# Waits for landed gathers in three gather passes of a graph network kernel

**Profiler page.** One profiled execution on the slowest core, in us unless ns is written; L12 is line 12 of the kernel. 1 busy time (PEld: TensorE's weight loads), 2 busy tenths in 40 slices (PEclk: granted clock), 3 DMA queues, 4 the chain that ended last, 5 costly groups with the idle time before them and its releaser, 6 DMA issues. The chain is left out here.

```text
span 4103.9 us, 55376 instructions
## 1 busy us (share of the span) xinstructions
PE 2916.8 (71%) x12689; PEld 2057.4 (50%) x12689; DVE 2731.5 (67%) x6373; ACT 1904.7 (46%) x5697; POOL 2424.5 (59%) x2206
## 2 busy tenths in 40 slices
PE   4555555266677795566766587888888778888886
PEld 3333333134444463344444355666666366666665
DVE  3334433577777755355555659988888489888895
ACT  3344444211111133222323436888877258888883
POOL 5666665366666301666666027888886078888880
PEclk7666667588888897677667799999999899999998
DMA  5655444366666522344444268999998589999993
GB/s 161 133 143 136 134 133 104 121 189 196 198 205 190 162 80 78 106 114 111 115 112 111 41 179 206 225 224 222 224 224 180 171 191 224 225 223 225 227 211 109
DMA packets 363216, 673.17 MB, mean 164 GB/s; under 512 B 65028, under 2 KB 167413, under 8 KB 362910
## 3 DMA queue, kind: packets, MB, share of 16 engines
q0 software_dynamic: 160896, 403.63, 43.7%
q1 hardware_dynamic: 197902, 262.18, 19.6%
q10 hardware_dynamic: 4112, 3.83, 0.3%
HBM read 579.68 MB, written 89.74 MB: 163 GB/s over the span
## 5 line engine op out<-in xcount | busy, mean ns | idle before, releaser
L1971 POOL DMA_INDIRECT t_kv<-kv_tab,srcT x440 | 707.4, 1608 | 434.3 <-ACT t_kv L2131 307.0
L1539 POOL DMA_INDIRECT grow<-h_tab,srcT x440 | 415.8, 945 | 283.3 <-issue 102.1
L575 POOL DMA_INDIRECT grow<-h_tab,srcT x440 | 419.8, 954 | 246.7 <-issue 117.9
L951 POOL DMA_INDIRECT grow<-x_tab,srcU x416 | 393.2, 945 | 245.8 <-issue 108.3
L1967 POOL DMA_INDIRECT t_kv<-kv_tab,srcT x440 | 458.2, 1041 | 134.0 <-issue 127.3
L2205 PE MATMUL bank<-we,t_aT 128*128 128x256 f32 x1760 | 452.4, 395 | 30.0 <-DMA t_aT<-attrT_tab 24.1
L1086 PE MATMUL bank<-grow,oh 128*128 128x272 f32 x832 | 325.2, 498 | 197.6 <-DVE acc L1004 105.8
L2186 ACT ACTIVATE t_kv<-t_kv 128x64 f32<-128x64 f32 x1696 | 445.0, 333 | 0.0
L754 PE MATMUL bank<-grow,oh 128*128 128x258 f32 x440 | 208.8, 576 | 291.1 <-DVE acc L648 167.8
L2217 PE MATMUL bank<-H,t_ohT 128*128 x2640 | 371.0, 277 | 24.9 <-DVE H L2071 14.2
L2205 PEld LDWEIGHTS bank<-we,t_aT 128*128 128x128 f32 x1760 | 339.0, 199 | 80.6 <-DMA t_aT<-attrT_tab 25.4
(11 more groups left out here) (427 smaller groups left out, 6107.0 us busy)
## 6 DMA issues: line engine op xcount, KB each, us to landing
t_aT<-attrT_tab SPq DMA_DIRECT2D x110, 512.0 KB
H<-in_edge_attr SPq DMA_DIRECT2D x440, 64.0 KB
attrT_tab<-H SPq DMA_DIRECT2D x55, 512.0 KB
t_ohT<-place_tab SPq DMA_DIRECT2D x110, 256.0 KB
H<-lo_tab SPq DMA_DIRECT2D x55, 256.0 KB
grow<-h_tab,srcT POOLq DMA_INDIRECT x880
place_tab<-H SPq DMA_DIRECT2D x55, 256.0 KB
wbig<-place_tab SPq DMA_DIRECT2D x55, 256.0 KB
```

The source lines that it names most:

```text
L575: nc.gpsimd.indirect_dma_start(out=grow[:, t % RA, :], out_offset=None, in_=h_tab, in_offset=bass.IndirectOffsetOnAxis(ap=srcT[:, t:t + 1] ...
L951: nc.gpsimd.indirect_dma_start(out=grow[:, t % RA, 0:F], out_offset=None, in_=x_tab, in_offset=bass.IndirectOffsetOnAxis(ap=srcU[:, t:t + ...
L1539: nc.gpsimd.indirect_dma_start(out=grow[:, t % R2, :], out_offset=None, in_=h2_tab, in_offset=bass.IndirectOffsetOnAxis(ap=srcT[:, t:t + 1 ...
L1971: nc.gpsimd.indirect_dma_start(out=kv[:, u, :], out_offset=None, in_=kv_tab, in_offset=row, compute_op=ALU.add).then_inc(g_ready[u], 16)
```

**Old kernel.**

| | us |
|---|---|
| time, median of 3 runs | 3823.48 |
| lowest and highest run | 3821.44, 3827.70 |
| span of the profiled execution | 4103.9 |
| GpSimd busy in it | 2424.5 (59%) |
| TensorE busy | 2916.8 (71%) |
| VectorE busy | 2731.5 (67%) |
| ScalarE busy | 1904.7 (46%) |

**Reference program.**

```python
# layer 0, one of two heads
e = jnp.exp(-jax.nn.leaky_relu(s_l[src] + s_r[dst], negative_slope=0.2))
row_sum = jax.ops.segment_sum(e, src, num_segments=N)
h_prime = jax.ops.segment_sum(e[:, None] * h[dst], src, num_segments=N)
out = jax.nn.elu(h_prime / row_sum[:, None])
# layer 1
msg = h[edge_src] + relvectors[edge_rel]
red = jax.ops.segment_sum(msg, edge_dst, num_segments=h.shape[0])
# layer 2: softmax of scores by target, then
agg = jax.ops.segment_sum(h_src * attn_weights[:, None], tgt, num_segments=N)
# layer 3: two transformer convolutions with edge attributes
```

**Change tried.** Ahead of every fourth gather of the three phases (but the first), GpSimd waits until the gather before it has landed. The gathers of `attend` are as before.

```diff
+LANDED = 4
 ...
+        def landed_before(pool, t, ring):
+
+            if t % LANDED == 0 and t:
+                pool.wait_ge(g_ready[(t - 1) % ring], gathered(t - 1, ring))
+
 ...
                         for t in range(ET):
+                            landed_before(pool, t, RA)
                             if t >= RA:
                                 pool.wait_ge(products, pairs_behind(t - RA))
 ...
                         for t in range(EU):
+                            landed_before(pool, t, RA)
                             if t >= RA:
                                 pool.wait_ge(products, t - RA + 1)
 ...
                         for t in range(ET):
+                            landed_before(pool, t, R2)
                             if t >= R2:
                                 pool.wait_ge(products, t - R2 + 1)
```

**Forecast.** The prediction took GpSimd to become the limit of all three passes: 1.25 us more for each of 324 groups of four gathers, 405 us, added to 3823 us gives 4228 us, with a range of 4070 to 4440 us.

**After the run.** Slower: a run takes 16.2% more time than it did.

| | before | after |
|---|---|---|
| time, median, us | 3822.82 | 4442.81 |
| lowest and highest run, us | 3821.44, 3827.70 | 4440.64, 4446.75 |
| span of the profiled execution, us | 4103.9 | 4440.4 |

The kernel became slower by 620 us: ratio 1.1624, 95% interval 1.1606 to 1.1643. The two profiled executions differ by only 336.5 us. The one of after agrees with its timed runs to 3 us; the one of before is 281 us longer than its own timed runs. That gap is the clue to this case.

A forecast was written before the change was run, and what follows sets the result against it.

The forecast's parts named there:

- How long four gathers take with the waits: Three passes, after the change: four gathers take 7.1 us as likeliest, 6.7 us at least and 8.2 us at most.
- a landing takes at least 2.0 us after the issue: Third pass: VectorE, waiting for the eighth gather, went on 2.0 us after its issue ended; 3.5 us in the first.
- The 2.4 us taken as the likeliest: Each new wait in the three passes: a landing of 2.4 us, nearer the quiet case, since the queues drain.
- How long four gathers took before: Three passes, before the change: 5.8 to 5.9 us for four gathers, of which 5.0 us is undisturbed issue.
- all the slack there is: Three passes: 0.8 to 0.9 us per four gathers of waits for a free slot, set by engines consuming the rows.
- The forecast's own bounds for the growth of the passes: Three passes: 0.85 to 2.35 us more for each of 324 groups of four gathers, 275 to 760 us in all.
- the phases behind only start later: Phases behind the passes: they are only shifted to a later start, with no further term in the sum.
- The way to the other side: Timed passes: consumers set the pace, deep rings hide the waits, time stays 3823 us; chance of within 0.2% 0.04.

**Why the prediction was wrong.**

The forecast was a loss of 405 us, to 4228 us; the kernel lost 620 us, to 4443 us, 3 us above the upper bound of the stated range, 4440 us. It came out slower, as forecast, because of GpSimd's waits for landings, as forecast. One term of the sum was mis-sized: the time that four gathers took before the change.

**The main cause of the 620 us.** GpSimd issues a gather in 0.95 us and begins the next 0.30 us later, and in the timed runs this rate sets the pace of the three passes. With the change, 321 of these gaps of 0.30 us become waits for a landing, 2.1 us long where nothing disturbs them and 2.4 us by the mean, and there is next to no slack to take them up. With half of the waits the loss was 302 us, 1.90 us a wait, against 1.93 us a wait with all. With the waits taken out and replaced by a delay of 1.24 us that has nothing to do with any transfer, the loss was 341 us, 86% of the whole delay. With the waits set on a gather that was issued four places back, and so had nearly always landed, 22 us of the loss were left.

**How long four gathers take with the waits: right.** The forecast was 5.0 - 0.3 + 2.4 = 7.1 us, bounded by 6.7 and 8.2 us. The profile after shows 7.12, 7.23 and 6.96 us. That a landing takes at least 2.0 us after the issue, read from the start of one pass, was near enough: the shortest ones need 1.65 to 1.75 us. The 2.4 us taken as the likeliest were right: the gaps that a landing ended were 2.47, 2.63 and 2.29 us long by the mean of each pass.

**How long four gathers took before: this step failed.** The forecast put it at 5.85 us, with 0.8 to 0.9 us of waits for a free slot, "all the slack there is", and charged only 1.25 us for each group (for 324 groups, though there are 321 waits, a slip of 4 us). These numbers were those of one profiled execution of 4103.9 us, while the timed runs took 3823 us. Profiled a second time, the unchanged kernel spans 3826.7 us, and its passes take 551.4, 536.3 and 549.7 us: 5.01, 5.16 and 5.00 us for four gathers. The three passes together are 1637.4 us, not 1903.7 us; the 266 us between them are the slack that did not exist. GpSimd did not become the limit of the passes by the change, it was the limit already: in the first and third pass of the second profile none of its gaps is longer than 0.32 us. Nor were the stops in the first profile all waits for a free slot: in the first pass 32.6 us of its idle time were ended by a product of TensorE, which frees a slot, and 72.9 us by something else; in the third pass these were 54.7 and 72.0 us. From the second profile the change adds 783.6 + 752.0 + 765.4 - 1637.4 = 663.6 us to the passes. The span grows by 4440.4 - 3826.7 = 613.7 us, as 50 us come back between and behind the passes.

**The range.** The forecast's own bounds for the growth of the passes, 275 to 760 us, contain the 620 us. The stated range of 4070 to 4440 us kept only the part up to 617 us, for which no reason was given.

**The 50 us that come back.** The forecast let the phases behind only start later. From the second pass's last gather to the third pass's first one, the unchanged kernel needs 227.9 us and the changed one 190.3 us, which is 38 of the 50 us; the rest is 3 us between the first two passes, 8 us behind the third and 1 us ahead of the first. The second pass and the stretch behind it, by the windows view, first of the second profile of before, then of after (length; busy us and count of TensorE, its weight loads, VectorE, ScalarE and GpSimd; granted clock as a share of full speed; DMA share; GB/s):

```profile
680.80:1217.10 536.30, 390.59 (x1422) 243.62 (x1422) 436.33 (x922) 68.64 (x127) 393.05 (x416) 0.90 0.72 220
1217.10:1445.00 227.90, 179.70 (x678) 114.50 (x676) 139.57 (x344) 80.07 (x160) 7.10 (x7) 0.90 0.24 78
```

```profile
908.80:1660.80 752.00, 517.55 (x1517) 307.34 (x1517) 469.59 (x989) 73.26 (x136) 392.57 (x415) 0.74 0.53 163
1660.80:1851.10 190.30, 151.75 (x582) 98.75 (x581) 107.95 (x276) 75.34 (x151) 7.10 (x6) 0.89 0.22 71
```

VectorE does 922 operations beside the gathers before and 989 after: behind the last gather it still has 34 tiles to add in the unchanged kernel and 4 in the changed one. So the consumers were some 30 tiles behind, and their rest ran on alone. In the second pass, then, the waits hit a small backlog. With the pure delay in place of the waits the same stretch was 193.3 us long. This and the 17 us by which the second pass's own gaps exceeded 0.30 us, not 0.85 us for every four gathers, is what slack the kernel has.

**The way to the other side: its condition was named, and did not hold.** The forecast's strongest rival said that in the timed runs the consumers set the pace and the rings hide the waits. The timed runs did differ from the profile, but the other way: with less slack than the profile, not more. The warning stood in the table of the kernel before: a profiled execution 281 us above the timed runs. Had the forecast asked what gather rate the three passes must have for those 281 us to go, it would have found 1903.7 - 281 = 1623 us for 1296 gathers, 1.25 us each, which is just the undisturbed issue; with 1.25 us for every gather the same 7.1 us give 2.1 x 321 = 674 us, less the 50 us that come back.

**What stays open.** Why GpSimd and the engines that use the rows stood still for some microseconds at a time in the first profiled execution wasn't settled. TensorE's granted clock was lower in it too (0.84 against 0.90 in the second pass); whether that is a cause or an effect isn't shown. Whether the profiler did it or chance is unknown; the second profile of the same kernel and those of all the variants agree with their timed runs. The latest landings of the first pass, up to 15 us after the issue, stand beside transfers of SyncE: in the changed kernel GpSimd's longest gap, 13.81 us up to 115.38 us, follows eight loads that SyncE issued from 99.72 us on, and with the waits set on the gather two or four places back the longest gaps stand at the same eight loads. That these loads cause them is likely but wasn't tested by a run without them.

**What to carry to other kernels.**

When the profiled execution and the timed runs differ by some per cent, don't trust a slack read from the profile; ask first whether the gap is the slack, and profile again. A wait for a DMA's landing on the engine that issues the DMAs costs the whole rest of the flight each time (here 1.9 us of the kernel's time), where that engine's issue rate sets the pace as it did here. The rings of 32 and 40 slots didn't help, since they hide late consumers and not a late issuer. If issue must be bounded, wait for a gather that is already down: four places back cost 0.6% of the time instead of 16%.

**What the runs showed of the hardware.**

- An undisturbed indirect gather of 128 rows occupied GpSimd for 0.95 us, and the next started 1.25 us after it began, in the first pass, where the DMA engines were 0.63 busy, as in the third, where they were 0.49 busy. The median landing was 2.8 us after the issue began in the third pass and 3.4 us in the first; late ones took up to 10.7 us without any wait and 14.5 us with them.
- With a wait every four gathers the shortest landing stayed at 2.6 to 2.7 us. The median fell from 3.4 to 2.8 us in the first pass and from 3.5 to 2.9 us in the second, and stayed at 2.8 us in the third. With the delay of 1.24 us and no landing waited for it was 2.8 us in the first pass too, so the slower issue does this and no emptied queue is needed. At most 0.6 us a landing was gained, at a price of 1.9 us a wait.
- The granted clock of TensorE in the second pass, a mean between its two levels of 1.2 and 2.4 GHz, was 0.90 of full speed before, with 390.59 us busy in 536.3 us, and 0.74 after, with 517.55 us busy in 752.0 us. The pass's 832 matmuls with gathered rows grew from 471 to 567 ns by the mean. TensorE was idle for 234 us of the pass after, 137 us of it until gathered rows had landed, so it wasn't the limit.
